# The bias of the softmax exponentials, made on ScalarE instead of VectorE

## What was changed

The negative of the scale is kept beside the scale: a second constant (minus_const) is made once at the start by VectorE, and a second product (exp_minus) once per tile by GpSimd. With it ScalarE makes the bias of a slot by one activation (Copy with a scale) on the 128x4 maxima, ahead of the four exponentials. VectorE's tensor_scalar of each slot is gone, with its waits; its maxima wait for the bias of two slots before instead, which frees the buffer.

```diff
+        minus_const = sb("minus_const", [P, 1])
...
+        exp_minus = sb("exp_minus", [P, 1])
...
                 dve.tensor_scalar(exp_const[:, :], undo[:, WQ:WQ + 1], SCALE, None, ALU.mult).then_inc(const_ready, 1)
+                dve.tensor_scalar(minus_const[:, :], undo[:, WQ:WQ + 1], -SCALE, None, ALU.mult).then_inc(const_ready, 1)
...
-                            dve.wait_ge(const_ready, 2)
+                            dve.wait_ge(const_ready, 3)
...
                 dve.wait_ge(s_ready, n + 1)
+                dve.wait_ge(s_biased, positive(n - 1))
                 dve.tensor_reduce(score_max[:, par, :], heads, AX_X, ALU.max).then_inc(s_maxed, 1)
-                dve.wait_ge(exp_done, positive(n - 1))
-                if g == 0:
-                    dve.wait_ge(exp_scaled, on["b"] + 1)
-                dve.wait_ge(s_maxed, n + 1)
-                dve.tensor_scalar(exp_bias[:, par, :], score_max[:, par, :], exp_scale[:, 0:1], -1.0, ALU.mult,
-                                  ALU.mult).then_inc(s_biased, 1)
...
                 if g == 0:
-                    act.wait_ge(exp_scaled, on["b"] + 1)
+                    act.wait_ge(exp_scaled, 2 * on["b"] + 2)
+                act.wait_ge(s_maxed, n + 1)
+                act.activation(exp_bias[:, g % 2, :], score_max[:, g % 2, :], ACT.Copy, scale=exp_minus[:, 0:1]).then_inc(s_biased, 1)
                 act.wait_ge(p_lo, positive(n - 1))
                 act.wait_ge(s_biased, n + 1)
...
-                        pool.wait_ge(const_ready, 1)
+                        pool.wait_ge(const_ready, 2)
...
                     pool.tensor_tensor(exp_scale[:, :], kv_undo[:, 0:1], exp_const[:, :], ALU.mult).then_inc(exp_scaled, 1)
+                    pool.tensor_tensor(exp_minus[:, :], kv_undo[:, 0:1], minus_const[:, :], ALU.mult).then_inc(exp_scaled, 1)
```

## What the kernel has to compute

```
x = x + xattn(layernorm(x), ctx)    # 32 query heads, 8 key/value heads, 32 columns each
x = x + ffn(layernorm(x))           # rank-8 experts: 64, gates from the top 16
...
scores = jnp.einsum('bhgqd,bhkd->bhgqk', Q, K) * scale
w = jax.nn.softmax(scores, axis=-1)
y = jnp.einsum('bhgqk,bhkd->bhgqd', w, V)
...
z_gated = (z * gate[..., None])
out = jnp.einsum('bsn,on->bso', z_gated, B_w) * SCALING
```

## Baseline

| what | value |
| --- | --- |
| time, median of 3 runs | 1601.19 us (1601.08 to 1602.64) |
| time of the profiled execution | 1604.53 us |
| span of the profile | 1602.7 us |
| busy over the span | TensorE 91%, VectorE 73%, ScalarE 55%, GpSimd 37% |
| one steady iteration, from 801.59 to 846.84 us | 45.25 us; TensorE busy 44.38, VectorE 34.27, ScalarE 25.86, GpSimd 17.43 |
| 310 to 1402 us (1092.00 us) | TensorE busy 1070.88, granted clock 1.00 |
| all 256 bias instructions on VectorE (L870) | 153.8 us busy, 601 ns in the mean |
| the nine of the steady iteration's stretch, 801 to 847 us | shortest 229, median 230, longest 2082 ns |

### Its profile

One profiled execution on the slowest core, in us unless ns is written; L12 is line 12 of the kernel. 1 busy time (PEld: TensorE's weight loads), 2 busy tenths in 40 slices (PEclk: granted clock), 3 DMA queues, 4 the chain that ended last, 5 costly groups with the idle time before them and its releaser, 6 DMA issues.

```text
span 1602.7 us, 44401 instructions
## 1 busy us (share of the span) xinstructions
PE 1453.7 (91%) x15807; PEld 965.9 (60%) x15807; DVE 1170.3 (73%) x2521; ACT 876.7 (55%) x1772; POOL 586.9 (37%) x541
## 2 busy tenths in 40 slices
PE   2455699999999999999999999999999999999877
PEld 2345466666666666666666666666666666666433
DVE  7767577877777777777777777777777778777553
ACT  4256855555555555555555555555555555565430
POOL 1123733344334334343344334344343333343220
PEclk9677899999999999999999999999999999999999
DMA  9533556555556655565556555555556555565440
GB/s 349 164 73 90 110 126 129 137 131 127 135 130 144 140 128 128 131 139 122 137 136 143 134 129 135 128 132 125 138 134 145 130 128 138 129 128 111 96 87 27
DMA packets 463515, 209.34 MB, mean 131 GB/s; under 512 B 420299, under 2 KB 445003, under 8 KB 461676
## 3 DMA queue, kind: packets, MB, share of 16 engines
q1 hardware_dynamic: 463468, 208.72, 55.8%
HBM read 66.01 MB, written 16.78 MB: 52 GB/s over the span
## 4 chain that ended last, share of the span: by engine, by line
DVE 31%; issue 26%; PE 15%; ACT 14%; POOL 9%; DMA 2%; DVEq 1%; ACTq 1%; POOLq 1%; SPq 0%
ACT wkv_raw L1248 9%; PE lin L523 8%; DVE score_max L865 5%; DVE exp_bias L870 4%; POOL wkv_raw L1428 4%; PE lin L538 3%; POOL ctx_l L1468 3%; DVE xn L848 3%; PE turn L505 2%; DVE on_l L893 2%; DVE k_stack L921 2%; ACT wkv_raw L1236 2%; DVE x_in L848 2%; DVE amax L721 1%; DVE qf_l L901 1%
## 5 line engine op out<-in xcount | busy, mean ns | idle before, releaser
L1248 ACT ACTIVATE wkv_raw<-scores,exp_bias,exp_scale 128x128 f32<-128x128 f32 x1024 | 383.9, 456 | 353.9 <-DVE exp_bias L870 353.9
L1428 POOL TENSOR_TENSOR wkv_raw<-wkv_raw 128x512 f16<-128x512 f32 x256 | 296.2, 1157 | 701.6 <-ACT wkv_raw L1236 701.5
L538 PE MATMUL lin<-xt_h,wq_space 128*128 128x128 f16 x4096 | 382.3, 222 | 0.9 <-DVE wq_space L753 0.9
L523 PE MATMUL lin<-wo_space,wkv_raw 128*128 128x512 f16 x1536 | 365.8, 382 | 4.2 <-DMA wkv_raw<-on_l 4.2
L538 PE MATMUL lin<-xt_l,wq_space 128*128 128x128 f16 x2048 | 368.4, 221 | 0.0
L538 PEld LDWEIGHTS lin<-xt_h,wq_space 128*128 128x128 f16 x4096 | 320.7, 99 | 1.9 <-DVE wq_space L753 1.2
L523 PEld LDWEIGHTS lin<-wo_space,wkv_raw 128*128 128x128 f16 x1536 | 142.0, 98 | 151.8 <-DMA wkv_raw<-on_l 4.8
L538 PEld LDWEIGHTS lin<-xt_l,wq_space 128*128 128x128 f16 x2048 | 203.0, 99 | 0.0
L523 PE MATMUL lin<-b_space 128*128 128x512 f16 x768 | 188.2, 383 | 1.4 <-DVE b_space L855 1.4
L523 PE MATMUL lin<-a_space 128*128 128x512 f16 x768 | 182.3, 381 | 3.3 <-DVE a_space L855 2.6
L865 DVE TENSOR_REDUCE score_max<-scores 128x4 f32<-128x512 f32 x256 | 174.8, 683 | 8.7 <-PE scores L625 5.6
(11 more groups left out here) (141 smaller groups left out, 2539.2 us busy)
## 6 DMA issues: line engine op xcount, KB each, us to landing
x_in<-x SPq DMA_DIRECT2D x32, 512.0 KB, 4.0
ctx_raw<-ctx_t SPq DMA_DIRECT2D x32, 512.0 KB, 3.8
qt<-qf_h SPq DMA_DIRECT2D x512, 32.0 KB, 1.9
wq_space<-x SPq DMA_DIRECT2D x31, 512.0 KB, 3.5
out<-wo_space SPq DMA_DIRECT2D x31, 512.0 KB, 2.9
qt<-qf_l SPq DMA_DIRECT2D x256, 32.0 KB, 2.4
wq_space<-wq SPq DMA_DIRECT2D x4, 1024.0 KB, 10.9
wo_space<-wo SPq DMA_DIRECT2D x4, 1024.0 KB, 9.7
```

Of the source, the lines that this page charges most:

```text
L523: m = pe.matmul(lin[b][:, :], lhs[:, k, :], rhs[:, block, :], start=(k == 0 and n == 0), stop=(k == last and n == 2))
L538: m = pe.matmul(dst, w[:, KT * h + n, e * P:(e + 1) * P], t[:, n, :], start=False, stop=(n == KT - 1 and p == 2))
L1248: e = act.activation(probs[:, g % 2, head], scores[g % 2][:, head], ACT.Exp, bias=exp_bias[:, g % 2, j:j + 1], scale=exp_scale[:, 0:1])
L1428: pool.tensor_tensor(p_l[par], probs[:, par, :], p_h[par], ALU.subtract).then_inc(p_lo, 1)
```

## Expected

TensorE was taken to bound the steady iterations; 0.69 + 0.09 us won in each of 29 iterations, about 23 us, gave 1578 us, range 1570 to 1590 us.

## Timing with the edit

New time over old: 0.9773, so faster.

| | before | after |
| --- | --- | --- |
| time, median | 1601.13 us (4 runs, 1600.78 to 1602.64) | 1565.62 us (4 runs, 1563.05 to 1566.93) |
| ratio | | 0.9773, 95% interval 0.9761 to 0.9785 |
| span of the profile | 1602.7 us | 1562.7 us |
| one steady iteration (gating to gating, mean of 20) | 45.27 us | 44.06 us |
| TensorE busy, 310 to 1402 us (1092.00 us) | 1070.88 us | 1091.03 us |

The change takes 2.3% off the time, 35.5 us between the medians. In them the first gating of z starts 7.3 us earlier (207.51 against 214.77 us), the 26th 36.4 us earlier (1310.38 against 1346.81) and the last 40.1 us earlier. So the steady iterations bring most of it, about 1.2 us each.

The account below looks back on a forecast made before the run.

Parts of the forecast that it names:

- the two waits of TensorE: Steady iterations, both on VectorE: 0.7 us at the z transposes and 0.18 us at the transposes of the second norm.
- the wait at the z transposes: Slot 3, behind the gating of z: gating starts some 2 us earlier, so the 0.69 us per iteration goes.
- the second wait: Transposes of the second norm: half of 0.18 us goes, as a removed instruction stands ahead of the norm's statistics.
- ramp and tail: Before and after the steady iterations: expected to stay as they are.
- the eight activations on ScalarE: Ahead of each group of exponentials: at most 2.6 us per iteration on an engine idle 19 of 45 us, off the path.
- the way to the other side: Activations delay ScalarE's copies; half of 2.6 us reaches TensorE, 0.45 us per iteration lost, 1614 us; slower given 0.04.

## Review

### Why the prediction was right in its mechanism and too small in its sum

The main cause. In every steady iteration VectorE's multiplication of 128x4 maxima in slot 3 ran beside a 128x1024 subtraction on GpSimd that had started 0.08 us before it; the multiplication took 2.08 us there and takes 0.23 in the slots where nothing holds it up. The gating of z stood behind it on VectorE, and TensorE, which has work all the rest of the time, waited for it. Making the bias on ScalarE takes the multiplication out of that place. With the subtraction on GpSimd cut into two halves, and the bias left on VectorE in all slots, the multiplication took 1.11 us and the kernel fell from 1602.4 to 1579.1 us; with the bias of slot 3 alone made on ScalarE the kernel took 1576.1 us; with all biases made there but the old multiplication kept on VectorE as well, into a tile that nobody reads, it took 1605.9 us. The Trainium skill has the rule in "SBUF — State Buffer", section "SBUF: two separate sides": VectorE and GpSimd share a pair of ports; of a GpSimd instruction and a VectorE instruction in a 2-port mode the one that starts first keeps the pair for the whole instruction while the other blocks. The traces agree in both directions: with GpSimd first the norm takes 1.56 us in place of 0.81; with the norm first GpSimd's subtraction of a slot's low part takes 1.57 us in place of 1.16. The mode in which VectorE ran is not in the traces.

The time forecast was 1578 us, 1570 to 1590; it is 1565.6 us. What failed is the size of the two waits of TensorE: 0.78 us per iteration in the sum, 1.31 us from start to start. Point by point:

- That TensorE bounds the steady iterations, and that its two waits are what there is to win: right. It was idle for 21 of 1092 us before and for 1 us after.
- That the wait at the z transposes goes because the gating starts 2 us earlier: right. The three kernels just named show it: the wait is gone in the two that free the gating, and back in the one that keeps the multiplication ahead of it.
- That half of the second wait, at the transposes of the second norm, goes: mis-sized, all of it went. The multiplication of slot 0, only 0.23 us long, stood ahead of the norm's statistics. Without it they start some 0.6 us earlier, counted from the start of the slot's maxima, and that puts the norm ahead of a GpSimd subtraction that used to start 0.14 us before it: it takes 0.81 us, not 1.56. With the bias of slot 0 alone on ScalarE the kernel took 1585.9 us, 16.5 less than the 1602.4 of the kernel before.
- That the two waits are worth what the profile calls idle, 0.69 and 0.18 us: this is the term that was mis-sized most. A 128x512 matmul is recorded as 0.38 us but the next one starts 0.21 us later, so each pause hides some 0.17 us in the matmul ahead of it. From start to start the waits cost 0.86 and 0.35 us, and the transposes behind a pause took another 0.05 us. The sum had 0.78 us per iteration, 23 us in all. The iterations became 1.21 us shorter (45.27 to 44.06), and from the first gating of z to the last the profiled execution of after is 32.9 us shorter than that of before.
- That ramp and tail stay as they are: not quite. In the profiled executions the first gating of z starts 7.3 us earlier, 1.4 us of it ahead of any bias; the tail behind the last gating keeps its length (14.3 and 14.4 us). Since iterations and ramp together give the 40.0 us between those two executions and the medians differ by 35.5, some of this is variation between executions. What else shortens the ramp stays open: in the kernel that kept the old multiplication beside ScalarE's the first gating also starts 4.5 us earlier than in that trace of before, 0.8 us of it ahead of any bias, so VectorE's multiplication is not all of it.
- That the eight activations on ScalarE stay off the path: right. One took 0.29 us in the mean, 2.3 us per iteration, against the bound of 0.33 us in the prediction. From the figures in the Trainium skill's "ScalarE: Activation LUTs", section "What ACT_TABLE_LOAD costs", one can estimate 0.28 us for four columns with an immediate bias and the scale held in a tile (186 ns, 93 ns for that operand, 0.833 ns for each column). The trace agrees: 0.28 to 0.30 us by slot. TensorE is never seen waiting for these activations, and the way to the other side, 1614 us if half of their time reached TensorE, did not come.

The two parts do not simply add: slot 3 alone brought 26 us, slot 0 alone 16.5 us, all eight slots 35.5 us. With both pauses gone an iteration takes 44.06 us where the 1.3 us of the two pauses would give about 43.95. The difference lies at the first product with V of a slot: in 13 of 23 iterations after the change it starts 0.11 to 0.37 us later than before behind the matmul in front of it, waiting for the DMA that turns the probabilities, 2.5 us in all. The other six slots were not run by themselves. Slot 1's multiplication takes 1.53 us beside another GpSimd instruction, and does so still with slot 3 alone on ScalarE, where an iteration takes 44.30 us. That is the 43.93 us of an iteration without any of these pauses and the 0.36 us still lost at the X transposes, so slot 1's multiplication cost TensorE nothing there.

### What to carry to other kernels

Where a tiny instruction on VectorE has a median of 0.23 us and a maximum of 2.1, look at what GpSimd runs at that time, and at who waits behind it. Here cutting GpSimd's instruction in two (1579 us) and moving the tiny one of slot 3 to ScalarE (1576 us, both from 1602) each took the wait away. Count a pause of TensorE from the start of one matmul to the start of the next and compare with the same place in an undisturbed row: the idle time shown left out 0.17 us of each pause here, as the recorded end of a matmul lies behind the start of the next. And when an instruction ahead of a close race goes, ask who now wins the race: here a norm that starts 0.25 us ahead of GpSimd's instruction in place of 0.14 us behind it is 0.75 us shorter.

### What the runs showed of the hardware

The gating of z, which reads one operand from PSUM and one from SBUF, took 0.74 us whether GpSimd's subtraction ran beside it (after the change) or hardly at all (before), and the subtraction took its usual 2.14 us beside it: not every pair of instructions on these two engines holds each other up. Two halves of a GpSimd subtraction issued back to back took 2.27 us against 2.13 in one, and VectorE's multiplication, begun 0.07 us behind the first, ended with it, after 1.11 us, though the second followed at once.
